# Start-up loads moved between two DMA queues, more filler products, and new issue orders in a two-layer graph kernel

**Profiler page.** How to read it: one execution, slowest core, us unless ns; L and a number is a source line. 1 busy time by engine, 2 the same in 40 slices (tenths; PEclk the granted TensorE clock), 3 DMA queues, 4 the chain that set the end, 5 groups by cost and what they waited for, 6 DMA issues and landing times.

```text
span 152.2 us, 3498 instructions
## 1 busy us (share of the span) xinstructions
PE 142.3 (93%) x955; PEld 121.0 (80%) x955; DVE 120.5 (79%) x552; ACT 105.8 (70%) x291; POOL 90.8 (60%) x173
## 2 busy tenths in 40 slices
PE   6699999999999999999999999999999999979950
PEld 2377887888889888979799878888979797968830
DVE  0797999799998989998997999589756666698622
ACT  0646623676887866894969793978894967678871
POOL 8333385974808498934799395919756438183330
PEclk9978999999999999999999999999999999999996
DMA  3996402211221426051406522022220100022225
GB/s 112 269 297 168 125 20 69 69 37 36 73 81 59 126 82 187 22 167 42 125 19 179 163 61 86 0 69 69 69 78 26 46 0 4 0 68 70 69 73 144
DMA packets 26136, 13.16 MB, mean 86 GB/s; under 512 B 890, under 2 KB 26115, under 8 KB 26115
## 3 DMA queue, kind: packets, MB, share of 16 engines
q1 hardware_dynamic: 25398, 12.59, 29.2%
q10 hardware_dynamic: 716, 0.33, 0.8%
HBM read 8.72 MB, written 4.19 MB: 85 GB/s over the span
## 4 chain that ended last, share of the span: by engine, by line
PE 82%; DVE 6%; ACT 3%; issue 3%; ACTq 2%; DMA 2%; DVEq 0%
PE b_hg L996 19%; PE b_agg L1006 9%; PE b_e L1033 9%; PE b_hg L1022 8%; PE b_turn L953 8%; PE b_pv L1042 8%; PE b_v L1015 8%; PE b_hg L995 5%; PE b_v L953 4%; PE b_e L1031 2%; DMA K_w<-in_L_gnn_K_w 2%; ACT att L442 2%; DVE pool_of_tiles L699 2%; DVE steep L749 1%; ACTq L257 1%
## 5 line engine op out<-in xcount | busy, mean ns | idle before, releaser
L996 PE MATMUL b_hg<-w_hg,pool_of_tiles 128*128 128x256 f32 x128 | 33.8, 387 | 0.0
L680 DVE BATCH_NORM_STATS2 bn<-pool_of_tiles 128x6 f32<-128x128 f32 x128 | 27.4, 277 | 3.7 <-DMA pool_of_tiles<-in_x 3.5
L996 PEld LDWEIGHTS b_hg<-w_hg,pool_of_tiles 128*128 128x128 f32 x128 | 25.1, 196 | 5.3 <-issue 0.6
L346 POOL TENSOR_SCALAR pool_of_tiles<-pool_of_tiles,neg_mean,rstd 128x128 f32<-128x128 f32 x60 | 26.8, 459 | 1.1
L353 POOL TENSOR_TENSOR pool_of_tiles<-att,pool_of_tiles 128x512 f32<-128x512 f32 x15 | 19.1, 1281 | 8.8 <-ACT att L442 8.7
L478 ACT ACTIVATE p<-logits,neg_max 128x128 f32<-128x128 f32 x64 | 20.4, 393 | 4.0 <-DVE neg_max L755 4.0
L336 POOL TENSOR_SCALAR neg_mean<-mv 128x4 f32<-128x4 f32 x16 | 3.1, 193 | 31.1 <-DVE mv L684 30.8
L442 ACT ACTIVATE att<-b_pv,rinv 128x128 f32<-128x128 f32 x64 | 18.1, 372 | 1.7 <-DVE rinv L762 1.7
L487 ACT ACTIVATE th<-b_hg 128x512 f32<-128x512 f32 (+1 forms) x17 | 9.8, 577 | 13.1 <-PE b_hg L996 13.1
L699 DVE TENSOR_SCALAR pool_of_tiles<-pool_of_tiles,mv,rstd 128x128 f32<-128x128 f32 x64 | 18.7, 358 | 0.0
L1042 PE MATMUL b_pv<-hW,pT 128*128 128x129 f32 x128 | 17.2, 277 | 1.3 <-ACT pT L471 0.9
(11 more groups left out here) (124 smaller groups left out, 260.0 us busy)
## 6 DMA issues: line engine op xcount, KB each, us to landing
adj<-in_adj SPq DMA_DIRECT2D x16, 256.0 KB, 3.0
pool_of_tiles<-in_x SPq DMA_DIRECT2D x15, 256.0 KB, 3.0
out<-pool_of_tiles SPq DMA_DIRECT2D x15, 256.0 KB, 2.4
out<-pool_of_tiles SPq DMA_DIRECT2D x2, 128.0 KB, 2.3
pool_of_tiles<-in_x ACTq DMA_DIRECT2D x1, 128.0 KB, 2.7
pool_of_tiles<-in_x SPq DMA_DIRECT2D x1, 128.0 KB, 2.5
W_loop<-in_L_gnn_W_loop SPq DMA_DIRECT2D x1, 64.0 KB, 2.4
Wg_loop<-in_L_gnn_Wg_loop SPq DMA_DIRECT2D x1, 64.0 KB, 2.4
```

Of the source, the lines that this page charges most:

```text
L346: ins = pool.tensor_scalar(graph(xn1[r], b), graph(x1[g % Y_RING], b), neg_mean[r][:, b:b + 1], rstd[1][r][:, b:b + 1], ALU.add, ALU.mult)
L680: ins = nc.vector.bn_stats(bn[k][r][:, b, :], graph(tile, b))
L996: ins = nc.tensor.matmul(hg_view[:, b, :], graph(h0T[g % 2], b), w_hg[:, :], start=False, stop=b % 2 == 1)
```

**Starting point.**

| what | value |
|---|---|
| time, median of 3 (lowest to highest) | 156.0 us (155.57 to 156.58) |
| the profiled execution: its own time, its span | 154.03 us, 152.2 us |
| TensorE busy (matmul) | 142.3 us, 93% of the span |
| VectorE, ScalarE, GpSimd busy | 120.5, 105.8, 90.8 us |
| share of the chain that ended last: TensorE, VectorE, ScalarE, DMA | 82%, 6%, 3%, 2% |

**Computes.**

```python
h = relu(layernorm(x))
# layer 0: gated relational convolution; with adj in {0, 1} only the "loop" relation counts
hl = h @ W_loop.T
g  = hl @ Wg_loop.T
x  = x + relu(adj_t @ ((hl + b_loop) * sigmoid(g + bg_loop)))
# layer 1: one-head attention over the neighbours
h = relu(layernorm(x))
v = h @ W_w.T + W_b
q = v @ Q_w.T + Q_b
k = v @ K_w.T + K_b
e = leaky_relu(q @ k.T / sqrt(128), 0.2)
a = softmax(where(adj == 0, -1e9, e))
x = x + relu(a @ v)
```

**Patch.** At the start the two gate bias rows no longer sit on one queue: ScalarE's queue issues `b_loop`, SyncE's issues `bg_loop` ahead of the gate weights. The three score weights go from ScalarE's queue to SyncE's, and the three score biases go the other way. TensorE issues four fillers behind the turned gate weights, then turns the score weights, then forms the gate product; before, it issued one filler, then the gate product, then the score weights, then two fillers. ScalarE folds the first half of the first ReLU ahead of the gate product. All five lists are put into a new order from group 2 or so on; the steps themselves stay the same. Close to the end `turn_p` of group 13 goes ahead of `turn_flag`, and `flag_all` goes behind the last second norm and `hw_to_sbuf` of group 14.

```diff
-        def load_gate_rows(engine):
-
+        def load_gate_row(engine, k):
+
+            name = ("L0_gnn_b_loop", "L0_gnn_bg_loop")[k]
             engine.wait_ge(rows_zeroed, 1)
-            engine.dma_start(rows[0:96:32, 0:D], t["L0_gnn_b_loop"].to_broadcast([3, D])).then_inc(rows_in, 16)
-            engine.dma_start(rows[0:96:32, D:2 * D], t["L0_gnn_bg_loop"].to_broadcast([3, D])).then_inc(rows_in, 16)
+            engine.dma_start(rows[0:96:32, k * D:(k + 1) * D], t[name].to_broadcast([3, D])).then_inc(rows_in, 16)
...
         def sync_program(sp, S):
             load_first_half(sp, S, 1)
+            load_gate_row(sp, 1)
             load_gate_weights(sp)
             load_x(sp, S, 1)
-            load_score_biases(sp)
+            load_score_weights(sp)
             load_adj(sp, S, 0)
             load_x(sp, S, 2)
...
         def scalar_program(act, S):
             fold_gate_weights(act)
+            relu_first(act, S, 0, half=0)
             fold_gate_product(act)
+            relu_first(act, S, 0, half=1)
             one_hot(act, S, 0)
-            relu_first(act, S, 0, half=0)
-            relu_first(act, S, 0, half=1)
+            gate_tanh(act, S, 0, half=0)
+            gate_tanh(act, S, 0, half=1)
             mask(act, S, 0)
-            gate_tanh(act, S, 0, half=0)
...
             flag_rows(dve, S)
             second_norm_last(dve, S, 0)
-            flag_all(dve)
             second_norm_last(dve, S, 1)
             hw_to_sbuf(dve, S, 14)
+            flag_all(dve)
             scores_to_logits(dve, S, 14)
...
         def tensor_program(pe, S):
             turn_gate_weights(pe)
-            keep_busy(1)
+            keep_busy(4)
+            turn_score_weights(pe)
             gate_product(pe)
-            turn_score_weights(pe)
-            keep_busy(2)
             turn_first(pe, S, 0, half=0)
             turn_first(pe, S, 0, half=1)
             keep_busy(1)
...
             relational(pe, S, 15)
+            hw_product(pe, S, 13, vals=16)
             turn_p(pe, S, 12, h1T=14)
-            hw_product(pe, S, 13, vals=16)
+            scores(pe, S, 13)
             turn_second(pe, S, 14, pT=13)
-            scores(pe, S, 13)
+            weighted(pe, S, 12)
             v_product(pe, S, 14, vT=14)
-            weighted(pe, S, 12)
             hw_product(pe, S, 14, hwS=14)
+            turn_p(pe, S, 13, h1T=15)
             turn_flag(pe, S)
-            turn_p(pe, S, 13, h1T=15)
             scores(pe, S, 14)
...
             @block.scalar
             def _(act):
                 load_first_half(act, main, 0)
-                load_gate_rows(act)
-                load_score_weights(act)
+                load_gate_row(act, 0)
+                load_score_biases(act)
                 act.wait_ge(constants, 4)
```

More of the change, by code:

```diff
@@ L282, in sync_program @@
             load_adj(sp, S, 4)
+            load_x(sp, S, 6)
             load_adj(sp, S, 5)
-            load_x(sp, S, 6)
             load_x(sp, S, 7)
@@ L288, in sync_program @@
             load_adj(sp, S, 6)
+            load_x(sp, S, 10)
             load_adj(sp, S, 7)
-            load_x(sp, S, 10)
+            store(sp, S, 0)
             load_x(sp, S, 11)
+            store(sp, S, 1)
             load_adj(sp, S, 8)
-            store(sp, S, 0)
-            store(sp, S, 1)
+            load_x(sp, S, 12)
             load_adj(sp, S, 9)
-            load_x(sp, S, 12)
-            store(sp, S, 2)
             load_adj(sp, S, 10)
             load_x(sp, S, 13)
+            store(sp, S, 2)
+            store(sp, S, 3)
             load_x(sp, S, 14)
             load_adj(sp, S, 11)
-            store(sp, S, 3)
+            load_x(sp, S, 15)
+            store(sp, S, 4)
+            store(sp, S, 5)
             load_adj(sp, S, 12)
-            store(sp, S, 4)
-            load_x(sp, S, 15)
             load_adj(sp, S, 13)
-            store(sp, S, 5)
             store(sp, S, 6)
+            store(sp, S, 7)
             load_adj(sp, S, 14)
             load_adj(sp, S, 15)
-            store(sp, S, 7)
             store(sp, S, 8)
@@ L379, in pool_program @@
             second_norm(pool, S, 5)
+            first_deviation(pool, S, 9)
             first_deviation(pool, S, 10)
             second_deviation(pool, S, 6)
+            second_norm(pool, S, 6)
             add_attention(pool, S, 2)
-            second_norm(pool, S, 6)
+            add_attention(pool, S, 3)
+            first_deviation(pool, S, 11)
             second_deviation(pool, S, 7)
-            first_deviation(pool, S, 11)
             second_norm(pool, S, 7)
@@ L388, in pool_program @@
             second_norm(pool, S, 8)
-            add_attention(pool, S, 3)
+            first_deviation(pool, S, 12)
             add_attention(pool, S, 4)
-            first_deviation(pool, S, 12)
+            add_attention(pool, S, 5)
+            second_deviation(pool, S, 9)
+            second_norm(pool, S, 9)
             first_deviation(pool, S, 13)
[L393 to L396, removed]
+            first_deviation(pool, S, 14)
             second_deviation(pool, S, 10)
             second_norm(pool, S, 10)
-            first_deviation(pool, S, 14)
+            add_attention(pool, S, 6)
+            add_attention(pool, S, 7)
             second_deviation(pool, S, 11)
+            second_norm(pool, S, 11)
+            second_deviation(pool, S, 12)
+            add_attention(pool, S, 8)
+            second_norm(pool, S, 12)
             first_deviation(pool, S, 15)
[L402 to L407, removed]
             second_deviation(pool, S, 13)
             second_norm(pool, S, 13)
+            add_attention(pool, S, 9)
             second_deviation(pool, S, 14)
@@ L517, in scalar_program @@
             fold_gate_weights(act)
+            relu_first(act, S, 0, half=0)
             fold_gate_product(act)
+            relu_first(act, S, 0, half=1)
             one_hot(act, S, 0)
-            relu_first(act, S, 0, half=0)
-            relu_first(act, S, 0, half=1)
+            gate_tanh(act, S, 0, half=0)
+            gate_tanh(act, S, 0, half=1)
             mask(act, S, 0)
-            gate_tanh(act, S, 0, half=0)
+            relu_first(act, S, 1)
+            fold_queries_keys(act)
+            one_hot(act, S, 1)
             mask(act, S, 1)
[L525 to L529, removed]
             gate_tanh(act, S, 1)
             relu_first(act, S, 2)
+            one_hot(act, S, 2)
+            fold_scores(act)
             gate_tanh(act, S, 2)
-            fold_scores(act)
             relu_second(act, S, 0)
             relu_first(act, S, 3)
+            one_hot(act, S, 3)
             v_to_sbuf(act, S, 0)
-            one_hot(act, S, 3)
             gate_tanh(act, S, 3)
@@ L543, in scalar_program @@
             v_to_sbuf(act, S, 1)
+            mask(act, S, 2)
+            one_hot(act, S, 5)
             pT_to_sbuf(act, S, 0)
             gate_tanh(act, S, 4)
-            mask(act, S, 2)
+            relu_second(act, S, 2)
             relu_first(act, S, 5)
-            relu_second(act, S, 2)
-            one_hot(act, S, 5)
             exponentials(act, S, 1)
             mask(act, S, 3)
+            pT_to_sbuf(act, S, 1)
             v_to_sbuf(act, S, 2)
-            pT_to_sbuf(act, S, 1)
-            one_hot(act, S, 6)
             attention(act, S, 0)
@@ L559, in scalar_program @@
             exponentials(act, S, 2)
+            one_hot(act, S, 6)
+            attention(act, S, 1)
+            v_to_sbuf(act, S, 3)
+            pT_to_sbuf(act, S, 2)
             one_hot(act, S, 7)
[L561 to L564, removed]
             gate_tanh(act, S, 6)
@@ L568, in scalar_program @@
             exponentials(act, S, 3)
-            mask(act, S, 5)
+            mask(act, S, 4)
             v_to_sbuf(act, S, 4)
+            pT_to_sbuf(act, S, 3)
             attention(act, S, 2)
             gate_tanh(act, S, 7)
-            pT_to_sbuf(act, S, 3)
+            mask(act, S, 5)
+            mask(act, S, 6)
+            relu_second(act, S, 5)
             relu_first(act, S, 8)
-            relu_second(act, S, 5)
             exponentials(act, S, 4)
-            one_hot(act, S, 8)
-            mask(act, S, 6)
-            one_hot(act, S, 9)
             v_to_sbuf(act, S, 5)
@@ L582, in scalar_program @@
             attention(act, S, 3)
+            one_hot(act, S, 8)
             gate_tanh(act, S, 8)
+            relu_second(act, S, 6)
+            one_hot(act, S, 9)
             relu_first(act, S, 9)
-            relu_second(act, S, 6)
             exponentials(act, S, 5)
+            pT_to_sbuf(act, S, 5)
+            v_to_sbuf(act, S, 6)
+            attention(act, S, 4)
+            gate_tanh(act, S, 9)
             mask(act, S, 7)
[L588 to L592, removed]
             relu_first(act, S, 10)
             relu_second(act, S, 7)
-            mask(act, S, 8)
[L596 to L604, removed]
+            one_hot(act, S, 10)
+            exponentials(act, S, 6)
```

(195 more changed lines are left out.)

9 lines of the change are left out of this document (4 added, 5 removed).

**Predicted.** TensorE was taken as the bound, busy 30.00 of 30.00 us in the middle at full clock. 156.0 - 1.3 (clock and K_w's shift) - 0.7 (end) + 0.4 (new stalls) = 154.4 us, range 152.6 to 156.9.

**Outcome.** Change in run time: -1.2%.

| kernel | median us (lowest to highest) | profiled execution: time, span | granted clock of it |
|---|---|---|---|
| before | 155.78 (154.31 to 156.58) | 154.03, 152.2 | 0.979 |
| changed | 153.24 (153.17 to 153.37) | 153.22, 151.2 | 0.998 |

The ratio is 0.9882, with a 95% interval of 0.9834 to 0.9930: faster by about 1.2%. The kernel before scatters over more than 2 us between its executions and the changed one over 0.2 us, so the ratio (1.8 us), the medians (2.5 us) and the two profiled executions (0.8 us) give different sizes of one gain. A ratio counts only executions that lie within 1.5% of the fastest of their kernel.

The account below looks back on a forecast made before the run.

Parts of the forecast that it names:

- a gain at the start: Start: three more fillers hold the clock over 9 to 14 us, chance one in two; 1.3 us with K_w's shift.
- a gain at the end: End: turning p of group 13 ahead of the flag takes a 0.9 us wait off the path; 0.7 us counted.
- a small loss by new stalls: The new orders of the engines' lists may add stalls costing some tenths; 0.4 us counted.
- a shift of the landing of `K_w`: Start: K_w, issued on another queue, lands within 0.5 us of its earlier 7.33 us; counted inside the 1.3 us.
- The start's price: Start, 9 to 14 us: a mean granted clock of 0.66 over 5 us costs about 1.7 us.
- The other wait that I hoped to shrink: End: TensorE's 0.9 us wait for pT may shrink; no separate size given within the 0.7 us.
- The middle: Between 30 and 60 us TensorE is fully busy, so new orders win next to nothing and can only add a stall.
- The way to a slower end: Start: gate weights land later behind the bias row, TensorE idles, the clock rises later; +1.7 us, 157.7 us, no end gain.

**Why the prediction was right, and which of its steps was wrong.**

The forecast was 154.4 us within 152.6 to 156.9 us; 153.24 us came. Its sum had a gain at the start, a gain at the end and a small loss by new stalls.

- **The start, the main cause.** I expected the granted clock of 9 to 14 us to come back from 0.66, by three more fillers in TensorE's idle hole ahead of the score weights (two others behind them go), with one chance in two, and counted 1.3 us together with a shift of the landing of `K_w`, one of the score weights. The clock rose to 1.00, and the first four gate products went from 1.71 to 0.86 us. The first relational product came 1.70 us earlier. With the start of the change alone, old orders behind it, the kernel took 152.53 us, less than the whole change; with one filler in place of four the changed kernel lost the clock again (0.74) and took 154.63 us. So the measured gain is mainly TensorE's clock at the start. The page "TensorE: Matmul & The Clock Gate" of the Trainium skill (section "What's actually happening") has the array's clock at one of two levels, set by how busy it has been of late; the trace agrees as to two levels, with gate products at 0.43 us each (1.71 us for four) and at 0.22 us.
- **The start's price.** I read the low clock as 1.7 us, by its mean of 0.66 over 5 us. Four fillers in the kernel before, which brought the clock back in the traced execution and left the loads alone, moved the first relational product by 1.29 us. The other 0.4 us of the 1.70 came with the moved loads and the new order of the first steps; no run moves that order alone.
- **The loads, mis-sized.** I took them for a shift of `K_w` by up to 0.5 us and gave them no part in the clock. It did move: the transposes that need it started at 7.01 instead of 7.37 us. But with the loads alone put back, four fillers in place, the clock over 9 to 14 us was 0.66 again and the kernel took 154.53 us; five executions at 153.87 to 154.13 us were still slower than the changed kernel. Fillers and loads are both wanted. Four kernels have four fillers and the moved loads, and none of their 22 executions took 0.9 us more than the fastest of its kernel. With four fillers alone in the kernel before, the median was 152.97 us, but executions at 152.61 us stand beside others at 154.29 and 154.75 us.
- **The size of the gain.** Executions of the kernel before differ: in 25 of them it took 152.65 and 153.03 us at a granted clock of 0.996 and 0.995 over the span, and 154.06 to 154.43 us at 0.976 to 0.977. The changed kernel took 153.17 to 153.37 us each time; against the first kind there is no gain. The medians show 2.5 us because most executions of before took longer than its profiled one (154.03 us): 18 of the 25 took 154.94 to 156.67 us, some of them at 0.990. What those lose beyond the 1.70 us is in no trace and stays open. The clock over the span is only a hint, as it also falls behind the last products: with the flag's reduction put back it was 0.989, with 1.00 over 9 to 14 us and 0.62 over 147 to 150 us.
- **The end, the step that failed.** I counted 0.7 us won, since with the turning of p, the exponentials of the scores, of group 13 ahead of the flag's transpose TensorE's wait of 0.9 us for the flag's column was to leave the path. The end became 1.27 us longer, from 17.60 to 18.87 us. The wait stayed at 0.9 us, now with the scores of group 14 behind it in TensorE's list in place of p, and a new one of 1.0 us, for the flag, came. Both come from VectorE: the new orders put three adds of GpSimd right beside its count, comparison and norms, which took 1.25, 1.19 and 2.06 us; in the kernel before one step was held up, the comparison with 1.17 us. With the two later adds held back behind the norms, both waits were gone, the end took 16.90 us and the kernel 151.11 us, 2.1 us less. Only then is the end 0.7 us shorter than that of before. I first laid this loss to the flag's reduction, on which TensorE waits 1.0 us; with it put back to its old place the end stayed at 18.86 us. The other wait that I hoped to shrink, 0.9 us for the turned p, belongs to the last weighted product and stayed.
- **The middle.** I expected nothing to be won there, since TensorE is busy for 30.00 of 30.00 us, and 0.4 us of new stalls. It went from 114.34 to 114.01 us; the stalls came at the end instead, and were larger.
- **The way to a slower end,** gate weights that land late behind the bias row, did not come: their transposes start at 4.85 instead of 4.63 us, right behind the first fillers.
- **Luck in the number.** The sum started from the median of 156.0 us, while the rows it used are those of an execution of 154.03 us. This start was 2.0 us too high for them, the end came out 2.0 us worse than forecast, and the two nearly cancel; what is left of the miss is the start and the middle, 0.4 and 0.7 us better than counted. From 154.03 us the same sum would have given 152.4 us, below the range.

**What to carry to other kernels.**

When TensorE idles for loads at the start, look at the granted clock of the stretch that follows: fillers in the hole and an earlier landing work together there, and several executions, not one, tell whether the clock is held. Set the granted clock beside the lengths of products of one shape. When engines' lists are put into a new order, look for steps of VectorE on SBUF data that now lie in time with GpSimd's long steps; the wait that TensorE shows is then only the last link. A start and an end that move apart should be measured apart, at points that both kernels pass.

**What was not expected of the hardware.**

Beside an add of GpSimd over 128 x 512 (1.27 us), some VectorE steps on SBUF data wait for its end: the count took 1.25 us, on the seam between two adds 0.16 us; the comparison took 1.19 us beside an add and 0.17 us without one; and both ended within 0.1 us of the add. Four norms took 2.06 us beside one and 1.11 us without. The page "SBUF — State Buffer" of the Trainium skill (section "Who interferes with whom") names the two engines' shared pair of ports and calls it "an exclusive lock"; the trace agrees for the count, the comparison and the norms. But not every step is held: a reduction over the same few columns took 0.17 us beside the third add of the changed kernel, and in the kernel before VectorE's logits, which read scores from PSUM and `steep` from SBUF, took 0.28 us each, as without an add, while the adds from 133.78 to 136.29 us ran:

```profile
134.23 0.28 DVE L755 CUSTOM_DVE_ANT_0 logits<-b_e,steep 128x128 f32<-128x128 f32 x1
```

Also, TensorE's clock in the kernel before fell without a long pause: ahead of the score weights its waits were 0.8 and 0.4 us, and at 9 us it had been at work again for over 1.5 us. In the profiled execution of the changed kernel the four fillers still took 0.43 us each, twice the 0.22 us of a later product of that shape; so there they did not keep a high clock, they filled the hole ahead of the rise. And the same kernel, by the times and clocks of its executions, lost the clock in some and kept it in others.
